# State norm and slot scale moved ahead of the query weights, fewer filler matmuls at the head, both weight halves on ScalarE's queue

## What was changed

`x`, the input norm's row and `cols` are now loaded by SyncE's queue, and both halves of the query and key matrices by ScalarE's. On TensorE ten fillers before the layer norm's means become four, one filler is added behind them, three before the transpose of the normed x become one, and three are added after it. The sums of the state's squares go ahead of `fold_query(0)`, and the spreading of the slot scale between the two folds. The other engines follow this order: GpSimd takes the power ahead of its first squares, ScalarE copies `rb` ahead of the high halves of A, and VectorE takes the input norm's row and the biases later.

```diff
 (SyncE)
             sp.dma_start(x_in[:], d["x"]).then_inc(in_x, 16)
+            sp.dma_start(iw_one[:], d["iw_row"]).then_inc(in_iw, 16)
             sp.dma_start(cols[:], d["cols"]).then_inc(in_cols, 16)
-            sp.dma_start(at["wqk"][:, 0:C * D], d["wqk"][:, 0:C * D]).then_inc(in_wqk, 16)
 (GpSimd)
             for s in range(ITERS):
+                pool.wait_ge(ms_read, s + 1)
+                pool.tensor_tensor(hr[0:N], hms[0:N], minus_half[0:N, 0:1], ALU.pow).then_inc(hr_ready, 1)
                 if s == 0:
                     pool.wait_ge(in_X[0], 16)
                     square_pair(0, ST)
-                pool.wait_ge(ms_read, s + 1)
-                pool.tensor_tensor(hr[0:N], hms[0:N], minus_half[0:N, 0:1], ALU.pow).then_inc(hr_ready, 1)
-                if s == 0:
 (ScalarE)
-            act.dma_start(iw_one[:], d["iw_row"]).then_inc(in_iw, 16)
-            act.dma_start(at["wqk"][:, C * D:], d["wqk"][:, C * D:]).then_inc(in_wqk, 16)
+            for w in range(2):
+                act.dma_start(at["wqk"][:, w * C * D:(w + 1) * C * D],
+                              d["wqk"][:, w * C * D:(w + 1) * C * D]).then_inc(in_wqk, 16)
...
                 if s == 0:
+                    take_rb(s)
                     high_folded(0)
                     high_folded(1)
                     high_context(0)
                     high_context(1)
                     high_query(s)
-                    take_rb(s)
 (TensorE)
             pe.wait_ge(idle_made, 1)
-            idle(2, 10)
+            idle(2, 4)
             pe.wait_ge(avg_made, 1)
             ln_means(0)
+            idle(2, 1)
...
-                    pe.wait_ge(iw_scaled, 1)
+                    pe.wait_ge(iw_scaled, 2)
...
                     spread_input_scale()
-                    idle(2, 3)
+                    idle(2, 1)
                     pe.wait_ge(ident_made, 1)
                     ln_turn(0)
+                    idle(2, 3)
+                    state_squares(s)
                     fold_query(0)
+                    spread_scale(s)
                     fold_query(1)
                     turn_context(0)
-                    state_squares(s)
                     turn_context(1)
                 query(s, HIGH, h16_hi)
                 query(s, LOW, h16_lo)
                 if s:
                     state_squares(s)
                 if s == 0:
-                    spread_scale(s)
                     turn_context(2)
 (VectorE)
             ln_variance(0)
-            dve.wait_ge(iw_spread, 1)
-            dve.tensor_scalar(iw_row[:], IW, WS, None, ALU.mult).then_inc(iw_scaled, 1)
             dve.wait_ge(in_cols, 16)
             dve.tensor_scalar(iw_ws[:], cols[:, C:2 * C], WS, None, ALU.mult).then_inc(iw_scaled, 1)
-            dve.wait_ge(iw_scaled, 2)
             ln_normal(0, x_in[:])
-            biases()
... (after h16's low half)
+            dve.wait_ge(iw_spread, 1)
+            dve.tensor_scalar(iw_row[:], IW, WS, None, ALU.mult).then_inc(iw_scaled, 1)
+            dve.wait_ge(iw_scaled, 2)
...
             for s in range(ITERS):
+                state_scale_start(s)
                 if s == 0:
                     dve.tensor_scalar(h_ws[:], h32[:, 0], WS, None, ALU.mult).then_inc(h_ws_done, 1)
+                    biases()
                     folded_query(0)
                     folded_query(1)
                     low_folded(0)
                     low_folded(1)
-                state_scale_start(s)
-                if s == 0:
                     low_context(0)
```

## What the kernel has to compute

```python
def rmsnorm(x, w, eps=1e-6):
    return x * jax.lax.rsqrt(jnp.mean(x * x, axis=-1, keepdims=True) + eps) * w

# slots: layernorm(x), 64 x 256 a core; P: ctx_1024, 1601 x 256 a core
Pn = rmsnorm(P, input_norm_w)
k_proj, v_proj = Pn @ Wk.T, Pn @ Wv.T
for _ in range(3):
    sn = rmsnorm(slots, slot_norm_w)
    q_proj = sn @ Wq.T
    scores = jnp.einsum('bkd,bmd->bkm', q_proj, k_proj) * 256 ** -0.5
    attn = jax.nn.softmax(scores, axis=-2)
    attn = attn / (jnp.sum(attn, axis=-1, keepdims=True) + 1e-6)
    slots = gru_cell(attn @ v_proj, slots, ...)
x = x + slots
x = x + attention(layernorm(x))     # 16 heads, position table
x = x + experts(layernorm(x))       # 8 experts, top 2
```

## Baseline

| what | value |
|---|---|
| runs of the kernel, us | 136.57, 136.29, 127.21 (median 136.29) |
| the profiled execution, us | 127.21, with a span of 125.4 on its slowest core |
| spans of the eight cores, us | 122.8 to 125.4 |
| TensorE busy with matmuls | 111.6 us, 89% of the span |
| VectorE busy | 73.4 us, 59% |
| ScalarE busy | 56.1 us, 45% |
| GpSimd busy | 20.9 us, 17% |
| chain that ended last | PE 51%, issue 25%, DVE 18%, ACT 2%, POOL 1% |

### Its profile

The page is one execution under the profiler, slowest core; times in us unless marked ns, Lnnn a source line. Parts: engine busy times, 40 slices in busy tenths (PEclk is TensorE's granted clock), DMA queues, the critical chain, the costliest instruction groups (busy, mean ns, idle before and its releaser), DMA issues.

```text
span 125.4 us, 3237 instructions; the slowest of 8 cores (122.8 to 125.4 us)
## 1 busy us (share of the span) xinstructions
PE 111.6 (89%) x1299; PEld 71.0 (57%) x1299; DVE 73.4 (59%) x256; ACT 56.1 (45%) x177; POOL 20.9 (17%) x31
## 2 busy tenths in 40 slices
PE   6998956999989699896989999949799999999992
PEld 2555836559959675595653793417273424555571
DVE  5188595875575954579465239998715584222200
ACT  4006999854635992279920244360620224222220
POOL 4015076200003039110661000000001000000000
PEclk9999996799999999999999999999999999999999
DMA  2699999989999998100006999997000000000000
GB/s 64 132 278 268 330 377 325 314 275 320 344 335 307 346 312 314 71 5 0 5 0 191 293 287 277 303 332 325 12 0 0 0 5 0 0 0 0 8 0 21
DMA packets 4927, 21.24 MB, mean 169 GB/s; under 512 B 942, under 2 KB 1457, under 8 KB 3505
## 3 DMA queue, kind: packets, MB, share of 16 engines
q1 hardware_dynamic: 4767, 20.78, 52.1%
q10 hardware_dynamic: 146, 0.26, 0.6%
HBM read 20.97 MB, written 0.07 MB: 168 GB/s over the span
## 4 chain that ended last, share of the span: by engine, by line
PE 51%; issue 25%; DVE 18%; ACT 2%; POOL 1%; POOLq 0%; DVEq 0%
PE bank L970 11%; PE bank L987 6%; PE bank L630 6%; PE bank L789 6%; PE bank L637 6%; PE bank L676 5%; PE bank L978 2%; PE bank L757 2%; DVE e L1114 2%; DVE mx L1120 2%; PE bank L658 2%; DVE arena L1236 1%; DVE e L1161 1%; DVE arena L1080 1%; PE bank L719 1%
## 5 line engine op out<-in xcount | busy, mean ns | idle before, releaser
L637 PE MATMUL bank<-idle 128*128 128x512 f16 x104 | 27.9, 404 | 3.4 <-DVE arena L1386 1.7
L637 PEld LDWEIGHTS bank<-idle 128*128 128x128 f16 x104 | 10.1, 106 | 15.2 <-issue 3.9
L472 ACT ACTIVATE e<-e,shift,rinv 128x64 f32<-128x64 f32 x31 | 13.2, 428 | 1.0 <-DVE shift L1127 0.9
L789 PE MATMUL bank<-arena,e 128*64 128x129 f32 x156 | 10.0, 276 | 2.3 <-DVE e L1161 2.2
L630 PE MATMUL bank<-q,arena 128*128 128x64 f16 x234 | 8.7, 199 | 2.7 <-DVE arena L1236 2.6
L789 PEld LDWEIGHTS bank<-arena,e 128*64 128x64 f32 x156 | 8.5, 136 | 3.6 <-DVE e L1161 3.0
L357 POOL TENSOR_TENSOR aqk<-aqk 128x1024 f16<-128x1024 f32 x4 | 8.4, 2132 | 11.6 <-ACT aqk L464 5.9
L614 ACT ACTIVATE arena<-bank 128x256 f32<-128x256 f32 x8 | 3.1, 384 | 15.4 <-PE bank L970 15.4
L630 PEld LDWEIGHTS bank<-q,arena 128*128 128x128 f16 x234 | 7.9, 102 | 3.5 <-DVE arena L1236 3.1
L1461 DVE SCALAR_TENSOR_TENSOR arena<-arena,bank 128x256 f32<-128x256 f32 x8 | 3.4, 419 | 10.7 <-ACT arena L614 10.7
L350 POOL TENSOR_TENSOR ln_r<-ln_var,minus_half 128x1 f32<-128x1 f32 x3 | 1.7, 554 | 35.2 <-DVE ln_var L1029 35.2
(11 more groups left out here) (201 smaller groups left out, 217.5 us busy)
## 6 DMA issues: line engine op xcount, KB each, us to landing
gu_early<-in_gu SPq DMA_DIRECT2D x4, 1024.0 KB, 22.9
aqk<-in_aqk SPq DMA_DIRECT2D x1, 2048.0 KB, 18.7
dn_early<-in_dn SPq DMA_DIRECT2D x4, 512.0 KB, 23.9
aqk<-in_gu SPq DMA_DIRECT2D x2, 1024.0 KB, 10.6
arena<-in_gu SPq DMA_DIRECT2D x2, 1024.0 KB, 13.3
arena<-in_ctx_main SPq DMA_DIRECT2D x3, 516.0 KB, 9.6
av<-in_av SPq DMA_DIRECT2D x1, 1024.0 KB, 20.8
wo<-in_wo SPq DMA_DIRECT2D x1, 1024.0 KB, 22.2
```

The lines of the kernel that those rows point to most:

```text
L472: ins = act.activation(e32[:, t], e32[:, t], ACT.Exp, scale=rinv[:, t:t + 1], bias=shift[:, t:t + 1], accum_out=sm[:, t:t + 1])
L637: pe.matmul(bank[:, b, :], idle16[:, 0:P], idle16[:], start=True, stop=True)
L789: last = pe.matmul(U[c * N:(c + 1) * N], e32[:, t], X[:, t, c], start=(t == 0), stop=(t == MT - 1))
```

## Forecast, written ahead of the run

The prediction took the layer norm of x and the weight folds to bound the first 13 us, with one chain behind: gains of 0.2 + 0.4, about 0.6 us, from 127.21 to 126.6 us; range 125.2 to 136.6.

## Measured

The kernel now needs 3.0% more time.

The changed kernel takes 1.0301 times the time of the kernel before, with a 95% interval of 1.0214 to 1.0389. The profiled executions are 132.58 us against 127.21 us.

A forecast was written before the change was run, and what follows sets the result against it.

The forecast's parts named there:

- Statistics at 3.37 us, transpose near 6: Layer norm of x at the head: statistics at 3.37 us, means at about 3.5, normed x transposed at about 6.
- From the transpose to the end of the folds: Query-weight folds on TensorE: first starts near 7.7 us, second ends near 9.9 with the spreading (0.43) between them.
- the 0.2 us that it counted as gained: End of the second fold: near 9.9 us instead of 10.10 before, so the fold itself gains only 0.2 us.
- Some 0.4 us falls away behind the query: Behind the query: some 0.4 us less in front of the next transposes and of ScalarE's squares.
- The weights: Folds start at 8.11 us, released by SyncE's weight half; with both halves on ScalarE's queue, weights at 5.5 to 7.
- The clock as the other side: New gaps keep TensorE slow through the folds: 1.99 us become nearly 4, time about 129; slower by over 2%: 10%.

## Afterwards

### Why the prediction was wrong

The prediction was 126.6 us, no change by 2%, with a gain of 0.6 us; the changed kernel was 3.0% slower, and the executions in the ratio took 131.1 to 132.6 us. The main cause is that TensorE ran the folding of the query weights at its lower clock. The two folds with the spreading of the slot scale between them took 4.7 us as a median of the cores, where the same three steps take 2.6 us at the full clock. Two runs show it. With loads and fillers (idle matmuls) as before and the new order alone the kernel took 1.0268 times as long, and 24 of 32 cores took 127 us or more. The same kernel with only the new wait of 0.7 us filled by three idle matmuls took 127.50 us, beside 127.06 to 128.14 of the kernel before, and one of 28 cores lay above 127.

**Statistics at 3.37 us, transpose near 6.** The forecast had the statistics of x at 3.37 us, the means behind the four fillers at about 3.5, and the transpose of the normed x at about 6. This assumed that x lands as before. It didn't: both weight halves are now issued by the other queue at the moment of x, and x took 2.8 to 4.0 us to land instead of 1.8 to 2.1. The means came at 4.89 us (median) and the transpose at 7.38, hardly earlier than the 7.49 of before. With the loads of before put back, x landed in 1.8 to 2.3 us and the transpose was at 6.00. The Trainium skill, page "DMA: Bandwidth & Descriptors", section "Queues, rings and completion order", says that each DMA engine goes round between the queues that have work for it, packet by packet. This agrees with the landing times here: x shares the engines with whatever the other queue has issued, even though it is first on its own.

**From the transpose to the end of the folds.** The forecast had the first fold near 7.7 and the end of the second near 9.9, so 3.9 us behind the transpose. Its own terms give 10.1 for that end (7.7, two folds of 1.99 together, 0.43 for the spreading), which leaves nothing of the 0.2 us that it counted as gained. At the full clock the distance was right: with the order alone it is 3.9 us on a core whose clock stayed up. It is nearly twice the 2.0 us of before, because the chain of VectorE's copy, ScalarE's square and TensorE's sums, which the first fold used to cover, now stands ahead of the folds. The first query matmul follows the transpose by 5.5 us instead of 3.9 (medians), so the order costs 1.6 us there. Only the earlier transpose could have paid for that, and it didn't come. What failed here is the speed: in the changed kernel the second fold ended at 14.1, which is 6.7 us behind the transpose. Of the 4.2 us that it came late, about 1.4 are the late transpose and the rest is the clock.

**"Some 0.4 us falls away behind the query."** This held: from the query to the third group of scores it is 7.34 us with the order alone and 7.40 in the changed kernel, against 7.80.

**The weights.** The prediction had the folds released by SyncE's weight half. That was so on the profiled core, by 0.17 us; on the other seven the fold followed the transpose by 0.13 to 0.15 us. Earlier weights had next to nothing to give.

**The clock as the other side.** The slow folds were named in the prediction, with about 129 us, and left out of the sum; slower by over 2% had a chance of 10%. This is what happened. The price of the folds themselves was right ("nearly 4" us; 4.1 measured, against 2.3 at the full clock). The price of the whole was too low, since more runs slowly than the folds: the three fillers (1.49 instead of 0.81 us), the squares (0.59 instead of 0.39) and the spreading (0.69 instead of 0.43). From the transpose to the query it is 8.4 us as a median, against 5.7 with the same order and three fillers and folds at the full clock: 2.7 us for the clock. Together with 1.8 us for the order and these fillers, less the 0.4 us behind the query and 0.1 of the earlier transpose, this is the 4.0 us by which the median core's span grew, from 124.4 to 128.4. The slowest core lost 5.3 us, since the folding of the value weights ahead of the first update took 7.6 us there, against 6.4 on the slowest core of before and 5.4 at the full clock.

**What kept the clock low.** With four fillers at the start the clock had not risen when the first fold began, on any core, even with x on time and a wait of only 0.39 us ahead of the means. With ten it rose on seven of eight cores of the order alone, but behind the wait for ScalarE's square it was low again on two of them, and on the eighth core it came up only within the second fold. One such core is enough, since the slowest counts. The Trainium skill, page "TensorE: Matmul & The Clock Gate", section "What's actually happening", states that 1.2 GHz is the default and that activity releases the higher clock. The trace agrees: three fillers take 1.49 us ahead of the slow folds of the changed kernel and 0.81 ahead of fast ones, and folds behind a stretch in which TensorE was busy for 0.64 of 1.70 us stand at a granted clock of 0.50. Which part of the head with four fillers keeps the clock low, the short wait or the small matmuls that stand where fillers stood, was not told apart. Nor is it known why the clock is low in the folding of the value weights on some cores and not on others.

### What to carry to other kernels

Idle matmuls at the head that look like a delay may be what pays for the clock of the work behind them; before cutting them or opening a wait ahead of heavy matmuls, look at how long the same matmul takes at both clocks, and on every core, since the slowest decides. A step that is moved ahead of long matmuls brings its whole chain of other engines with it, not its own duration: keep long matmuls in front of such a chain, to cover it. And a load that is made early can delay the loads issued beside it, even on another queue: here x went from 1.8 to 2.1 us to 2.8 to 4.0.

### What the runs showed that was not expected

The column of the granted clock reads 1.00 over the first microseconds of the runs, though three fillers there take 1.46 to 1.49 us and 0.82 later on. In the changed kernel it reads 1.00 even over the slow folds (core 6):

```profile
9.50:14.20 4.70, 4.70 (x12) 3.27 (x13) 1.99 (x8) 0.53 (x2) 1.84 (x3) 1.00 0.98 287
```

Only a fall that comes after a rise shows in it, as the 0.50 of two cores in other runs whose folds took the same 2.07 us each. At the head the durations have to be read, not the column.

VectorE's two last bias instructions, on 8 elements a partition, took 0.17 us each before and 0.47 and 0.53 us in the changed kernel, where GpSimd's power and squares ran at the same time. Whether that is the cause is open: with the order alone the first of them took 0.17 us on a core whose power ran beside it.
